# GpSimd's multiply of the attention probabilities, one instruction or three by heads

**Profile.** The page is one execution under the profiler, slowest core; times in us unless marked ns, Lnnn a source line. Parts: engine busy times, 40 slices in busy tenths (PEclk is TensorE's granted clock), DMA queues, the critical chain, the costliest instruction groups (busy, mean ns, idle before and its releaser), DMA issues.

```text
span 1490.3 us, 37147 instructions
## 1 busy us (share of the span) xinstructions
PE 1322.5 (89%) x8422; PEld 1151.9 (77%) x8423; DVE 1081.7 (73%) x4229; ACT 821.3 (55%) x3092; POOL 910.3 (61%) x783
## 2 busy tenths in 40 slices
PE   7899988889977999999978899898898669999994
PEld 3688878778865488888878798888887549988884
DVE  0457978779996287777656588888989867777763
ACT  0338766567762266665544586777777424444441
POOL 1314655456674088888876155565656638888887
PEclk9999999999996599999998999999998779999998
DMA  4201121112445067777773011121244327777776
GB/s 143 65 8 41 57 73 54 55 54 72 146 151 165 26 95 107 106 107 106 106 127 48 18 51 64 64 71 53 71 127 131 124 66 107 110 107 107 107 104 73
DMA packets 119344, 129.30 MB, mean 87 GB/s; under 512 B 14032, under 2 KB 110288, under 8 KB 119248
## 3 DMA queue, kind: packets, MB, share of 16 engines
q0 software_dynamic: 47040, 54.55, 25.3%
q1 hardware_dynamic: 72208, 73.68, 16.6%
HBM read 61.00 MB, written 67.17 MB: 86 GB/s over the span
## 4 chain that ended last, share of the span: by engine, by line
PE 26%; issue 25%; DVE 17%; POOL 16%; ACT 8%; DMA 6%; DVEq 1%; POOLq 1%; SPq 0%; ACTq 0%
POOL out L1363 8%; POOL x_between L1363 7%; ACT EX L782 6%; DVE xn L1013 4%; DMA x_between<-yt,spot 3%; PE SC L501 3%; PE YB L549 3%; PE SC L541 2%; PE YB L550 2%; PE YB L551 2%; DVE nmx L928 2%; DMA out<-yt,spot 2%; PE PT L541 2%; PE PT L501 2%; DVE PTl L918 2%
## 5 line engine op out<-in xcount | busy, mean ns | idle before, releaser
L782 ACT ACTIVATE EX<-SC,nmx 128x77 f32<-128x77 f32 x1024 | 320.1, 351 | 77.2 <-DVE nmx L928 77.1
L1363 POOL DMA_INDIRECT out<-yt,spot x142 | 220.4, 1552 | 63.8 <-issue 40.5
L1363 POOL DMA_INDIRECT x_between<-yt,spot x142 | 221.1, 1557 | 49.5 <-issue 40.1
L782 ACT ACTIVATION_READ_ACCUMULATOR EX<-SC,nmx 128x1 f32 x1024 | 236.1, 233 | 0.0
L549 PE MATMUL YB<-VW,PTh 128*128 128x256 f32 (+1 forms) x640 | 200.6, 313 | 0.4 <-DVE PTl L918 0.4
L550 PE MATMUL YB<-VW,PTh 128*128 128x256 f32 (+1 forms) x640 | 188.2, 294 | 0.0
L551 PE MATMUL YB<-VW,PTl 128*128 128x256 f32 (+1 forms) x640 | 187.5, 293 | 0.0
L1341 POOL DMA_INDIRECT expert_rows_in<-xn,slot x128 | 141.8, 1108 | 62.8 <-issue 33.9
L1333 POOL TENSOR_TENSOR rstd<-vre,neghalf 128x1 f32<-128x1 f32 x64 | 35.1, 549 | 227.1 <-DVE vre L1057 227.1
L1220 DVE SCALAR_TENSOR_TENSOR spot<-far,tok,spare 128x1 uint32<-128x1 f32 x284 | 60.0, 217 | 123.1 <-DMA x_between<-yt,spot 64.4
L1323 POOL TENSOR_TENSOR EX<-EX,rinv 128x1232 f32<-128x1232 f32 x64 | 143.6, 2243 | 7.8 <-DVE rinv L969 7.8
(11 more groups left out here) (220 smaller groups left out, 3871.8 us busy)
## 6 DMA issues: line engine op xcount, KB each, us to landing
xgt<-expert_rows_in SPq DMA_DIRECT2D x142, 132.0 KB
Wraw<-in_up SPq DMA_DIRECT2D x16, 512.0 KB, 4.8
Wraw<-in_dn SPq DMA_DIRECT2D x16, 512.0 KB, 5.8
xin<-in_x SPq DMA_DIRECT2D x32, 128.0 KB, 2.1
xr<-in_x SPq DMA_DIRECT2D x32, 128.0 KB, 2.6
x_between<-x SPq DMA_DIRECT2D x32, 128.0 KB, 2.1
xin<-x_between SPq DMA_DIRECT2D x32, 128.0 KB, 2.1
xr<-x_between SPq DMA_DIRECT2D x32, 128.0 KB, 2.5
```

Source lines behind the costliest of these rows:

```text
L782: m = f(EX[:, q, h * NKEY:(h + 1) * NKEY], SC[g][:, k:k + NKEY], ACT.Exp, bias=nmx[:, q, h:h + 1], accum_out=esum[:, q, h:h + 1])
L1363: g.indirect_dma_start(out=x, out_offset=bass.IndirectOffsetOnAxis(ap=spot[:, k, t.slot(4), :], axis=0), in_=yt[:, t.slot(4), :], in_offse ...
```

**Timings so far.**

- time, median of 3 runs: 1487.91 us (1486.05 to 1488.65)
- span of the profiled execution: 1490.3 us
- PE busy: 1322.5 us (89%)
- DVE busy: 1081.7 us (73%)
- ACT busy: 821.3 us (55%)
- POOL busy: 910.3 us (61%)
- the multiply, L1323, 64 times: 143.6 us, mean 2243 ns
- xn2, L1013, 64 times: 121.0 us, mean 1890 ns (min 405, median 2123)
- PE idle before L621 until DVE xn L1013 / slot L1017: 33.2 us, 30 times / 23.9 us, 23 times

**Task.**

```python
def xattn(h, ctx):                       # h = layernorm(x), 16 heads of 64
    scores = einsum('bhsd,bhkd->bhsk', q, k) * scale
    probs = softmax(scores, axis=-1)
    return einsum('bhsk,bhkd->bhsd', probs, v) @ Wo + bo
x = x + tanh(g_xattn[l]) * xattn(layernorm(x), ctx_768)
x = x + tanh(g_ffn[l]) * moe(layernorm(x))      # 8 experts, top 2, hidden 512
```

**Change tried.** The one multiply over 16 heads becomes three, over heads 0 to 6, 7 to 13 and 14 to 15, one after the other in the same place of GpSimd's program, and each adds one to the signal. TensorE waits before each of its three groups of turns for the piece that holds the group's columns. VectorE's wait before it overwrites the reciprocals counts three for each tile.

```diff
+PIECES = ((0, 7), (7, 14), (14, 16))
...
# TensorE, turn_probs(g)
+                        pe.wait_ge(nrm_d, t.done(T0 * 3, 3, less=2 - g))
                         if g == 0:
-                            pe.wait_ge(nrm_d, t.done(T0))
                             wait(pe, plo_d, t.done(T0 * 3, 3, less=3))
...
# VectorE, before the reciprocal
-                        wait(dve, nrm_d, r.at(-2).done(T0))
+                        wait(dve, nrm_d, r.at(-2).done(T0 * 3, 3))
...
# GpSimd
                         pool.wait_ge(rc_d, t.done(T0))
-                        e = EX[:, t.slot(2), 0:HK].rearrange("p (h k) -> p h k", k=NKEY)
-                        g.tensor_tensor(e, e, rinv[:, t.slot(2), :].unsqueeze(2).broadcast_to([P, H, NKEY]),
-                                        ALU.mult).then_inc(nrm_d, 1)
+                        for a, z in PIECES:
+                            e = EX[:, t.slot(2), a * NKEY:z * NKEY].rearrange("p (h k) -> p h k", k=NKEY)
+                            g.tensor_tensor(e, e, rinv[:, t.slot(2), a:z].unsqueeze(2).broadcast_to([P, z - a, NKEY]),
+                                            ALU.mult).then_inc(nrm_d, 1)
```

**Forecast.** In most attention steps TensorE was taken to wait for VectorE, and VectorE for GpSimd. Two further instructions at 0.1 us each, in some 48 steps, add 9.6 us to 1487.9: about 1497 us, range 1452 to 1507.

**After the run.** Change in run time: +0.57%.

The kernel with three pieces takes 1498.43 us (median of 4 runs, 1497.32 to 1499.46), beside 1488.28 us for the kernel before (1486.05 to 1491.36) in the same comparison: ratio 1.0057, 95% interval 1.0038 to 1.0077. By that ratio it is slower by 0.57%, some 8.5 us of 1488; the two medians lie 10.2 us apart.

A forecast was written before the change was run, and what follows sets the result against it.

The forecast's parts named there:

- a cost of 9.6 us: Attention steps where TensorE waits: 0.2 us later in each of some 48, added to 1487.9 us.
- the signals by piece bring nothing: TensorE turns a tile's probabilities a step after the multiply, several us after its end; no wait on it shows.
- VectorE would stay out at the boundaries between pieces: At about 1.0 and 2.0 us of GpSimd's multiply: x1's normalising stays out until the last piece or bias ends.
- eight GpSimd copies in a row: Nearest case, 67.80 to 69.37: a VectorE copy begun at 68.45 passed at none of their ends, ending at 72.96.
- The cost of an instruction, put at 0.1 us: Fixed cost of each further GpSimd instruction: estimated 0.1 us, at most the 0.20 us of one small copy.
- The number of steps, 48: Some 48 attention steps where TensorE waits, each expected to come 0.2 us later.
- TensorE's wait for the normalised rows was what a step paid: In most attention steps TensorE waits for VectorE's normalising of x1, held by GpSimd; idle about 1.0 us.
- the forecast's other way, some 1450 us: VectorE enters at the first boundary; TensorE's idle 1.0 us goes in some 40 steps; chance of faster by over 0.2%: 0.36.

**Why the prediction was right on the time, and where its steps were not.**

The main cause: each of the two further instructions costs GpSimd 0.145 us, 0.29 us for a tile, and GpSimd lies on the ring that sets the length of a step. That ring is the multiply and the bias on xr, then VectorE's slot instruction and 3.16 us of its work up to a variance, then GpSimd's power, two scatters and power. Steps of layer 1 grew from 10.32 us to 10.48 or 10.67. The granted clock wasn't the cause (0.98 over the multiplies of layer 1 before, 0.99 after). With the three pieces but TensorE's old single wait the kernel took 1495.3 us (ratio 1.0048); with five pieces 1505.5 us (1.0122); with one multiply and two tiny copies of 0.27 us together, elsewhere in GpSimd's step, 1497.4 us (1.0064), as with the change (1.0057).

- Forecast 1497 us, measured 1498.4; a cost of 9.6 us, measured 8.5 by the ratio and 10.2 by the medians. Direction and size held.
- That the signals by piece bring nothing, since TensorE turns a tile's probabilities a step later: held. The first turn of a tile came 3.7 us or more behind the end of its last piece, and 1.3 us in the first tile of a layer. Without the signals by piece the ratio was 1.0048 beside 1.0057, intervals overlapping. The profile's list of waits after does charge 17.2 us, five times, to the multiply, but the four long ones of these stalls end with VectorE's PTl: those of layer 0, 4.4 to 4.7 us where the loop turns, were there before at 4.0 to 4.1, and the next tile's first piece only happened to end at the same moment.
- That VectorE would stay out at the boundaries between pieces, argued from eight GpSimd copies in a row that let it in at no end: failed. Its normalising of x1 got in between pieces for 35 of 64 tiles and, ahead of the bias, behind the third for 5. The eight copies were one case, not a rule; the kernel before itself had 21 tiles in which it got in ahead of the bias.
- The cost of an instruction, put at 0.1 us: mis-sized; 0.145 us measured. The number of steps, 48, multiplied a loss of 0.2 us in each; in truth most steps in the middle of layer 1 grew by 0.1 to 0.35 us, and those of layer 0's loop lost and gained: 10.15 to 10.30 us where VectorE's small slot instruction behind the normalising was held, 10.01 to 9.64 where it got in too, at 2.60 us. Layer 0's stretch from its sixth multiply to its 25th is 210.3 us before and 210.9 after, layer 1's 195.4 and 199.8. At 0.29 us in each of the 62 steps the cost would have been 18 us; measured from the first multiply of each layer to its last, the steps grew by 8.8 us together. The first steps of a layer didn't change (5.82 and 7.63 us), and those in which VectorE got in lost less or gained. Of the 8.8 us, 1.5 are one step near the end of layer 0, 11.07 us before and 12.61 after; with TensorE's old single wait it took 11.35, so it is hardly the price of the pieces. That the sum was close is partly luck: too low a cost for an instruction, on more steps than in the end paid it.
- That TensorE's wait for the normalised rows was what a step paid: failed, and this is the step of most consequence. It also carried the forecast's other way, some 1450 us if VectorE got in early. VectorE did get in early, TensorE's wait before the turn fell from 0.99 to 0.26 us in such a step, and the step was still longer, 10.48 us beside 10.32. The early entry was not cashed because VectorE's next instruction, 0.15 us long with two SBUF inputs, was held for 1.09 us until GpSimd's bias had ended, and everything behind it in order with it. TensorE's wait came back in part as a new one: 8.5 us in all, 20 times, on PTl ahead of the product with VW, where 0.4 us had been. With that instruction moved behind one that GpSimd doesn't hold, the three pieces took 1482.5 us, and the step 9.95 us. The same move with the one multiply gave 1482.8 us (beside 1491.0 without it), so even then the three pieces gained nothing over the one.

This is the new wait, the last row here, from the list of TensorE's waits of the kernel after (what waited, for what, us in total, times, longest):

```profile
PE MB L622 <- DVE xn L1014: 38.0, 44, 2.6
PE PT L566 <- POOL EX L1325: 17.2, 5, 4.7
...
PE MB L622 <- DVE slot L1018: 12.3, 8, 1.6
...
PE YB L550 <- DVE PTl L919: 8.5, 20, 1.3
```

Without the second row, which is the one judged above, they are 58.8 us together, where the same three were 57.5 us before (33.2, 23.9 and 0.4). From the first multiply to the last, both layers together, TensorE's idle time went from 69 to 73 us: it didn't fall, it only moved.

What stays open is the rule by which a waiting VectorE gets in at one boundary and not at another. No run was made for it.

**What to carry to other kernels.**

Before pricing a change by the wait that it shortens, follow the chain around one whole step until it closes: an engine that shows 3.6 us of idle time in each step, as GpSimd did here, can still be on the ring that sets the step, and then each further instruction on it costs its fixed time in every step that this chain sets. An instruction that is let in earlier gains nothing if the next one on its engine is held by the same neighbour; put behind it one that isn't held, and only then count the gain. Signals at a finer grain pay only where a consumer waits for them.

**What the runs showed of the hardware that was not expected.**

- GpSimd's fixed cost in a row of tensor_tensor instructions is 0.145 us for each further one: 1232 columns took 2.21, 2.50 and 2.79 us from start to start of what follows, in one, three and five instructions.
- A VectorE instruction that waits for GpSimd gets in at some boundaries of GpSimd's back-to-back instructions and not at others. With three pieces it ended at 1.24 us (2 tiles), 2.3 (33), 2.7 (5) or 3.4 (20) after the first one's start; with five, in 28 tiles at no boundary, behind the bias. Whether it gets in isn't told by when it began to wait: it got in after a start at 0.87 us and stayed out after one at 0.69, in steps of the same loop.
- An instruction that gets in holds GpSimd back very little: from the first of three pieces to the start of the bias it took 2.54 to 2.60 us in place of 2.50 then.
- Small work is held too: the 128x2 slot instruction, 0.15 us by itself, took 1.09 us, until GpSimd's bias had ended.
